# Top-1 choice, capacity count and linear mixture in one block with the decay/MLP chunks

### What is the reference?

```python
# _L3_attn_ref: decay mixer and MLP, sequence by sequence
h2 = residual + out
hn2 = _rmsnorm(h2, norm2_w)
mlp_out = jax.nn.gelu(hn2 @ mlp_w1 + mlp_b1) @ mlp_w2 + mlp_b2
return h2 + mlp_out
...
# _L3_ffn_ref: xt = layernorm(x), T = 4096 tokens, Ee = 8 experts
C = T // Ee
logits = xt @ wg
probs = jax.nn.softmax(logits, axis=-1)
idx = jnp.argmax(probs, axis=-1)
mask = jax.nn.one_hot(idx, Ee, dtype=xt.dtype)
locations = jnp.cumsum(mask, axis=0) - mask          # over all tokens, in order
mask = mask * (locations < C).astype(xt.dtype)
gate = jnp.sum(probs * mask, axis=-1)
...
exp_out = jnp.einsum('ech,efh->ecf', exp_in, W) + b[:, None, :]
out = jnp.einsum('tec,ecf->tf', combine, exp_out)
...
x = x + _L3_attn_ref(_layernorm(x, axis=-1), ...)
x = x + _L3_ffn_ref(_layernorm(x, axis=-1), L3_ffn_wg, L3_ffn_W, L3_ffn_b)
```

### What does the change do?

The four blocks become one. The logits of chunks 0 to 5 are chosen and counted as group 0 inside step 7 of the pipeline, those of chunks 6 and 7 as group 1 between mixture tiles; the count of group 0 is carried to group 1. The tail of chunk 7 (normalise, turn, logits) moves between the first mixture tiles too. Each mixture tile now has separate banks for its low and high experts, its low experts are added by VectorE tile by tile with a drain between them, and GpSimd works on pairs of tiles. Weights and biases are loaded at the head of the block. Choice, prefix count and gates compute the same values as before.

```diff
-def decay_and_mlp(nc, net, d, wg, E, lg):
+def decay_mlp_and_linear(nc, net, d, out):
+    GROUPS = ((0, (B - 2) * TC), ((B - 2) * TC, NT))
+        low_bank, high_bank = (qps, ups[0], aps), (kps, ups[1], small)
...
@@ gpsimd, behind the steps
+            for u in range(NT // 2):
+                pool.wait_ge(scaled, 2 * u + 2)
+                pair = sc[u % 3]
+                nc.gpsimd.tensor_tensor(s2[:, :, :, :], pair[:, :, 0:2, :], pair[:, :, 2:4, :], ALU.add).then_inc(paired, 1)
+                pool.wait_ge(paired, u + 1)
+                nc.gpsimd.tensor_tensor(s1x[:, :, :], s2[:, :, 0, :], s2[:, :, 1, :], ALU.add).then_inc(summed, 1)
+                pool.wait_ge(summed, u + 1)
+                pool.wait_ge(low_added, 2 * u + 2)
+                xt = net.x[:, 2 * u:2 * u + 2, :]
+                nc.gpsimd.tensor_tensor(xt, xt, s1x[:, :, :], ALU.add).then_inc(high_added, 1)
@@ tensor
+            def products(t):
...
+                for q, bank, done in ((1, high_bank, high_ready), (0, low_bank, low_ready)):
+                    if t >= 3:
+                        pe.wait_ge((low_added, scaled)[q], t - 2)
+                    nc.tensor.matmul(bank[t % 3][:, :], net.xT[:, t * P:(t + 1) * P],
+                                     WT[:, HALF * q:HALF * (q + 1), :].rearrange("p e d -> p (e d)"),
+                                     start=True, stop=True).then_inc(done, 1)
...
+                if s == B - 1:
+                    pe.wait_ge(tri_ready, 1)
+                    count(0)
-                if here(s - 1):
+                if here(s - 1) and s < B:
                     turn_third(s - 1)
...
+            turn_gates(0)
+            products(0)
+            add_bias(0)
+            for t in range(1, NT):
+                products(t)
+                c = t // TC + 1
+                if t % TC == 1 and c < B:
+                    turn_gates(c)
+                if t % TC == 3 and c < B:
+                    add_bias(c)
+                if t == 2:
+                    pe.wait_ge(bias_added, 1)
+                    turn_third(B - 1)
+                if t == 4:
+                    logits(B - 1)
+                if t == 8:
+                    count(1)
@@ scalar, behind the steps
+            exponentials(0)
+            keep_gates(0)
+            root_third(B - 1)
+            act.wait_ge(gates_done, 1)
+            for t in range(NT):
+                if t == TC * (B - 2):
+                    act.wait_ge(gates_done, 2)
+                scale_high(t)
+                if t == 2:
+                    copy_third(B - 1)
+                if t == 7:
+                    exponentials(1)
+                if t % TC == 2 and t // TC + 1 < B:
+                    keep_gates(t // TC + 1)
@@ vector
+            def choose(g):
+                v.drain()
+                nc.vector.tensor_reduce(lm[:, part], lg[:, part, :], AX.X, ALU.max)
+                v.drain()
+                tt(sh[:, part, :], lg[:, part, :], bcast(lm[:, part], E), ALU.subtract).then_inc(shifted, 1)
+                tt(eq[:, part, :], lg[:, part, :], bcast(lm[:, part], E), ALU.is_equal)
...
+            def locate(g):
+                v.wait_ge(counted_in, g + 1)
+                nc.vector.tensor_copy(flat(tot[:, part, :]), bank[:, n:2 * n])
+                v.drain()
+                for e in range(E):
+                    nc.vector.tensor_tensor_scan(scan[:, part, e], net.ones[:, 0:b - a], tot[:, part, e], 0.0, ALU.mult, ALU.add)
...
+                v.wait_ge(exped, g + 1)
+                nc.vector.tensor_reduce(lsum[:, part], sh[:, part, :], AX.X, ALU.add)
...
+                tt(gates[:, part, :], loc[:, part, :], bcast(lsum[:, part], E), ALU.mult).then_inc(gates_done, 1)
+                v.drain()
...
+            def add_low(t):
+                v.wait_ge(low_ready, t + 1)
+                xt = net.x[:, t, :]
+                for e in range(HALF):
+                    last = stt(xt, low_bank[t % 3][:, tok(e)], gates[:, t, e:e + 1], xt, ALU.mult, ALU.add)
+                    if e < HALF - 1:
+                        v.drain()
+                last.then_inc(low_added, 1)
...
                 if here(s - 1):
                     add_output(s - 1)
                 if here(s + 1):
                     copy_keys(s + 1)
+                if s == B - 1:
+                    v.wait_ge(iota_ready, 1)
+                    choose(0)
                 if here(s - 1):
                     measure_output(s - 1)
...
+                if s == B - 1:
+                    locate(0)
             for t in range(NT):
+                if t % TC == 0:
+                    add_linear_bias(t // TC)
+                if t == 0:
+                    normal_third(B - 1)
+                add_low(t)
+                if t == 4:
+                    take_logits(B - 1)
+                    choose(1)
+                if t == 8:
+                    locate(1)
...
-def decay_and_linear(nc, net, d, out):
-        r = Router(nc, ctx, "m3", E)
-        decay_and_mlp(nc, net, d, d["L3_ffn_wg"], E, r.lg)
-        renew_semaphores(nc)
-        top1_prob(nc, r, "m3")
-        capacity_by_order(nc, net, r, B * S // E, "m3")
-        moe_linear_products(nc, net, d, r, E, out)
```

More of the change, by code:

```diff
@@ L402, in _ @@
             nc.vector.tensor_tensor(r.gate[:, :, 0], r.gate[:, :, 0], drop[:, :], ALU.add)
[L405 to L429, removed]
 def split3(nc, eng, e, src, dst, rest, drain):
@@ L2365, in decay_and_mlp @@
     EPS_RMS = 1e-6
+    E = d["L3_ffn_b"].shape[0]
+    HALF, CAP = E // 2, float(B * S // E)
+    GROUPS = ((0, (B - 2) * TC), ((B - 2) * TC, NT))
     assert QR <= ST
@@ L2388, in decay_and_mlp @@
         bst, std3, xn3 = two("bst", [TC, 6]), two("std3", [TC]), two("xn3", [TC, D])
+        lg, eq, oh, gates = (p.sb(n, [P, NT, E]) for n in ("lg", "eq", "oh", "gates"))
+        sh, loc, tot, scan = (p.sb(n, [P, NT, E]) for n in ("sh", "loc", "tot", "scan"))
+        lm, li, lsum, carry = p.sb("lm", [P, NT]), p.sb("li", [P, NT]), p.sb("lsum", [P, NT]), p.sb("carry", [P, E])
+        iota, tri = p.sb("iota", [P, NT, E]), p.sb("tri", [P, P])
+        WT, bd, gT = p.sb("WT", [P, E, D]), p.sb("bd", [TC * E, TC, D]), two("gT", [P], TC * E)
+        sc = [p.sb(f"sc{i}", [P, 2, HALF, D]) for i in range(3)]
+        s2, s1x = p.sb("s2", [P, 2, 2, D]), p.sb("s1x", [P, 2, D])
         tps, qps, kps = p.ps("tps"), p.ps("qps"), p.ps("kps")
@@ L2410, in decay_and_mlp @@
             p.sem(n) for n in ("measured", "std3_done", "xn3_done", "x3_turned", "xT_done", "lg_done", "lg_taken"))
+        bias_zeroed, linear_loaded, tri_filled, tri_ready, iota_ready = (
+            p.sem(n) for n in ("bias_zeroed", "linear_loaded", "tri_filled", "tri_ready", "iota_ready"))
+        oh_done, shifted, exped, counted_in, scanned, gates_done = (
+            p.sem(n) for n in ("oh_done", "shifted", "exped", "counted_in", "scanned", "gates_done"))
+        gates_turned, gT_done, bias_ready, bias_added, high_ready, low_ready, low_added, scaled = (
+            p.sem(n) for n in ("gates_turned", "gT_done", "bias_ready", "bias_added", "high_ready", "low_ready", "low_added",
+                               "scaled"))
+        paired, summed, high_added, stored = (p.sem(n) for n in ("paired", "summed", "high_added", "stored"))
         block = ctx.enter_context(nc.Block())
+        low_bank, high_bank = (qps, ups[0], aps), (kps, ups[1], small)
+        ov = out.rearrange("b (t p) d -> p (b t) d", p=P)
         def here(c):
@@ L2442, in _ @@
             sp.dma_start(w2[:, :, :], a("mlp_w2").rearrange("(g f) d -> f g d", f=P)).then_inc(mlp_loaded, 16)
-            sp.dma_start(wr[:, :], wg).then_inc(wr_loaded, 16)
+            sp.dma_start(wr[:, :], d["L3_ffn_wg"]).then_inc(wr_loaded, 16)
+            sp.dma_start(WT[:, :, :], d["L3_ffn_W"]).then_inc(linear_loaded, 16)
+            sp.wait_ge(bias_zeroed, 1)
+            for k in range(TC):
+                sp.dma_start(bd[E * k:E * (k + 1), k, :], d["L3_ffn_b"]).then_inc(linear_loaded, 16)
+            for c in range(B):
+                sp.wait_ge(high_added, TC // 2 * (c + 1))
+                sp.dma_start(ov[:, tiles(c), :], net.x[:, tiles(c), :]).then_inc(stored, 16)
+            sp.wait_ge(stored, 16 * B)
         @block.gpsimd
@@ L2492, in _ @@
                                     base=SUB - 1, pattern=[[SUB, NB], [0, R]], channel_multiplier=-1).then_inc(tab_ready, 1)
+            nc.gpsimd.iota(iota[:, :, :], pattern=[[0, NT], [1, E]], base=0, channel_multiplier=0, **io).then_inc(iota_ready, 1)
             pool.wait_ge(pb_loaded, 32)
@@ L2501, in _ @@
                     add_residual(s + 1)
+                if s == 0:
+                    nc.gpsimd.memset(tri[:, :], 1.0).then_inc(tri_filled, 1)
+                    pool.wait_ge(tri_filled, 1)
+                    nc.gpsimd.affine_select(out=tri[:, :], in_=tri[:, :], compare_op=ALU.is_ge, fill=0.0, base=-1,
+                                            pattern=[[1, P]], channel_multiplier=-1).then_inc(tri_ready, 1)
```

(149 more changed lines are left out.)

### What did one profiled run look like?

One profiled execution on the slowest core, in us unless ns is written; L12 is line 12 of the kernel. 1 busy time (PEld: TensorE's weight loads), 2 busy tenths in 40 slices (PEclk: granted clock), 3 DMA queues, 4 the chain that ended last, 5 costly groups with the idle time before them and its releaser, 6 DMA issues. The chain is left out here.

```text
span 1606.3 us, 21908 instructions
## 1 busy us (share of the span) xinstructions
PE 1293.9 (81%) x6692; PEld 720.0 (45%) x6692; DVE 1022.1 (64%) x2759; ACT 800.9 (50%) x1604; POOL 543.6 (34%) x717
## 2 busy tenths in 40 slices
PE   5899999999994238925689989956999995899497
PEld 1233333333322228912355556543666664677232
DVE  7778888888834655626878784323566654566355
ACT  2467777776773004526655544212554543566244
POOL 3342344233110024367355452410221113242066
PEclk7799999999997559965699999975999997899799
DMA  5111111111106202210223323411113130000001
GB/s 150 53 51 40 42 51 44 42 48 47 35 1 176 47 13 59 54 35 20 44 53 71 54 54 70 91 35 56 60 57 109 61 106 20 1 1 1 14 21 33
DMA packets 80774, 81.15 MB, mean 51 GB/s; under 512 B 19899, under 2 KB 64139, under 8 KB 80659
## 3 DMA queue, kind: packets, MB, share of 16 engines
q1 hardware_dynamic: 77327, 74.06, 17.5%
q0 software_dynamic: 2304, 4.72, 1.3%
q10 hardware_dynamic: 1028, 0.98, 0.2%
HBM read 64.32 MB, written 13.92 MB: 49 GB/s over the span
## 5 line engine op out<-in xcount | busy, mean ns | idle before, releaser
L960 DVE TENSOR_REDUCE a_nm<-a_aps 128x1 f32<-128x512 f32 x512 | 333.6, 687 | 74.6 <-PE a_aps L725 74.5
L924 ACT ACTIVATE a_prob<-a_sps 128x512 f32<-128x512 f32 x512 | 271.1, 597 | 114.3 <-PE a_sps L737 113.6
L725 PE MATMUL a_aps<-a_K,a_Q 96*128 96x512 bf16 x512 | 194.9, 401 | 12.3 <-DMA a_K<-k_parts 12.1
L737 PE MATMUL a_sps<-a_Q,a_K 99*128 99x512 bf16 x512 | 156.1, 384 | 1.2 <-ACT a_prob L924 1.2
L1429 POOL TENSOR_TENSOR p_h<-p_sl,p_t 128x512 f32<-128x512 f32 x72 | 105.6, 1485 | 143.1 <-ACT p_sl L1569 55.2
L746 PE MATMUL a_ops<-a_prob,a_Vg 128*32 128x512 f32 x1024 | 137.5, 611 | 0.0
L725 PEld LDWEIGHTS a_aps<-a_K,a_Q 96*128 96x128 bf16 x512 | 50.2, 98 | 139.8 <-DVE a_nm L960 90.0
L1569 ACT ACTIVATE p_sl<-p_up_a 128x512 f32<-128x512 f32 x72 | 42.9, 597 | 112.8 <-PE p_up_b L1459 112.8
L1955 POOL TENSOR_TENSOR c_h<-c_h,c_G 128x512 f32<-128x512 f32 x24 | 31.8, 1328 | 180.7 <-ACT c_h L2141 180.7
L434 POOL CAST a_ms<-a_mr 16x128 bf16<-16x128 f32 x32 | 9.0, 282 | 242.4 <-ACT a_mr L882 242.4
L1459 PE MATMUL p_up_b<-x_normT,p1w_w 128*128 128x512 f32 x144 | 76.4, 613 | 8.1 <-DVE p_t L1677 8.0
(11 more groups left out here) (526 smaller groups left out, 2676.8 us busy)
## 6 DMA issues: line engine op xcount, KB each, us to landing
p_G<-gates_by_expert SPq DMA_DIRECT2D x32, 512.0 KB
c_G<-choice_rows SPq DMA_DIRECT2D x32, 512.0 KB, 6.4
a_Q<-q_parts SPq DMA_DIRECT2D x192, 32.0 KB
a_K<-k_parts SPq DMA_DIRECT2D x31, 96.0 KB
q_parts<-a_partsq SPq DMA_DIRECT2D x7, 384.0 KB, 2.8
k_parts<-a_partsk SPq DMA_DIRECT2D x7, 384.0 KB, 2.8
token_outputs<-m0e_y SPq DMA_DIRECT2D x40, 64.0 KB, 1.5
m0w_w<-in_L_ffn_W SPq DMA_DIRECT2D x1, 2048.0 KB, 8.7
```

Source lines behind the costliest of these rows:

```text
L725: nc.tensor.matmul(aps[n % 3][:, :], Q[0:MAX, head, q * P:(q + 1) * P], K[0:MAX, head, :], start=True, stop=True).then_inc(a_ready, 1)
L737: nc.tensor.matmul(sps[(NS * u + k) % 3][:, :], K[0:KB, head, k % TC * P:(k % TC + 1) * P], Q[0:KB, head, :], start=True, stop=True).then_ ...
L924: nc.scalar.activation(prob[u % 2][:, k // TC, k % TC, :], sps[n % 3][:, :], ACT.Exp).then_inc(p_done, 1)
L960: nc.vector.tensor_reduce(nm[u % 2][:, s:s + 1], aps[n % 3][:, :], AX.X, ALU.max, negate=True).then_inc(a_used, 1)
```

### How long did it take before?

| | |
|---|---|
| time, median of 3 runs | 1598.77 us (1598.38 to 1604.21) |
| the profiled execution | 1608.24 us, its span 1606.3 us |
| TensorE busy | 1293.9 us (81%) |
| VectorE busy | 1022.1 us (64%) |
| ScalarE busy | 800.9 us (50%) |
| GpSimd busy | 543.6 us (34%) |
| mixture products on TensorE (L2962) | 128 passes, 62.6 us, 628 ns each |
| mixture adds on VectorE (L3012) | 128, 39.0 us, 346 ns each |
| mixture scalings on ScalarE (L2994) | 128, 36.6 us, 368 ns each |

### Faster or slower?

The edit saved 1.5% of the run time.

| | before | after |
|---|---|---|
| median | 1601.07 us (1598.38 to 1604.21, 4 runs) | 1576.96 us (1574.53 to 1577.91, 4 runs) |
| ratio, 95% interval | | 0.9845 [0.9825, 0.9866] |
| the profiled execution, its span | 1608.24 us, 1606.3 us | 1576.58 us, 1574.8 us |

A forecast was written before the change was run, and what follows sets the result against it. It took a serial chain on a nearly idle TensorE to bound the stretch before the mixture, and TensorE to pace the mixture. 22 + 7 - 3.5 - 1 = 24.5 us less gave 1574 us, range 1564 to 1585.

The forecast's parts named there:

- TensorE sets the pace of the mixture, 8.2 us a chunk instead of 9.16: Mixture: TensorE needs 8.2 us a chunk, VectorE 7.6; 1 us saved on each of about seven chunks, 7 us.
- First low add 22 us earlier: Between last MLP chunk and mixture: gates at about 1502.5, first low add near 1508 instead of 1530.24, 22 us earlier.
- I charge the earlier choice ... 2.5 us: Step 7: six operations of about 0.4 us delay chunk 6's measuring and so the last GELUs, 2.5 us.
- Group 1 and chunk 7's tail cost 3 to 4 us between the tiles: Mixture: choice and count about 5 us on VectorE, tail about 2 us on TensorE, giving back 3 to 4 us.
- 1.7 us a tile: VectorE in the mixture: four adds of 0.35 us, each with a 0.08 us drain gap, 1.7 us per tile.
- GpSimd's pairs lengthen the end by 1 us: End of the kernel: paired sums on GpSimd lengthen the very end by 1 us.
- The clock might halve in the mixture, 1617 us: Mixture: TensorE at about half clock, eight passes 6.34 instead of 3.65 us, over 43 us more, about 1617; slower given 0.03.
- The predicted sum, 24.5 us: Whole kernel: 22 + 7 - 3.5 - 1 = 24.5 us less.

### Why the prediction held, and where its terms were off

The change makes the kernel 24.1 us faster (medians 1601.07 and 1576.96 us), and this has two large causes and two small ones. They are read from the stretch between the add of chunk 6's MLP output and the end of the span, one trace for each kernel: 121.2 us before, 97.4 changed.

- VectorE's low adds made tile by tile. As the only edit to the kernel before, this brought 121.2 to 112.0, 9.2 us less, and the median from 1602.77 to 1591.13 us.
- Choosing and counting 24 tiles ahead of chunk 7, and running chunk 7's tail between mixture tiles: 8.5 us. The changed kernel with one group of 32 tiles behind chunk 7 took 105.9, and 1586.27 us in all. The 8.5 are net of a loss that a later place of the choice avoids: with that, the stretch was 90.6 and the median 1571.44 us, 5.5 under the changed kernel.
- Weights and biases loaded early: 3.6 us in the trace (117.6 with this alone). The times, 1600.13 against 1602.06 us, can't show it.
- The rest of joining the blocks: 2.7 us in the traces. The old blocks with early loads and the whole new form of the mixture took 108.6, the joined block with one group 105.9. Their medians, 1586.98 and 1586.27 us, don't show it. In the old blocks the choice and count waited for tables that GpSimd filled only then.

The terms of the prediction:

- *TensorE sets the pace of the mixture, 8.2 us a chunk instead of 9.16.* Right: 8.23 us, at a granted clock of 1.00. The prediction took this from the counts of passes, without naming what had held TensorE back; with tile by tile adds alone it was 8.23 as well, so it was VectorE's taking of two tiles at a time, whose banks came back together at the end of 2.66 us of adds. Another 2.2 to 2.5 us came off the mixture's start, since its first adds no longer wait for the second tile.
- *First low add 22 us earlier.* It was 18.3 (45.1 less 26.8 us after the output add). This is the step that failed, in its first term: "I charge the earlier choice ... 2.5 us". With that choice put behind the third normalisation instead, the stretch up to the first low add was 6.8 us shorter (20.0 against 26.8), so the term was 6.8 and not 2.5. The rest of that sum was near: without the charge it gives 20.4 us (1508 less 1485.1 less 2.5), and 20.0 was measured. The direct delay was as predicted, 2.4 us to the GELUs. What was missed is its effect on TensorE: its pause grew from 1.4 to 3.7 us, its granted clock then fell to 0.50, and the last up products, the count and the turns ran at half speed. The output add of chunk 7 came 5.1 us later. Then the clock fell to 0.50 again, and the first product of the mixture took 1.92 us for two passes, where with the later choice it took 1.08; the stretch behind the output add was 1.7 longer (6.9 against 5.2). TensorE paused 2.2 us ahead of that product in both kernels, and only the one that had been at half clock shortly before fell, so the length of a pause alone doesn't tell; why it fell stays open. By the Trainium skill, page "TensorE: Matmul & The Clock Gate", Part 1, the throttled state is the default and activity releases it; the changed kernel's trace agrees, with 0.50 behind the pause and 1.00 again once TensorE had been busy.
- *Group 1 and chunk 7's tail cost 3 to 4 us between the tiles.* Too high: the low adds' stretch is 66.3 us with them and 65.2 with one group, 1.1 us. It is 1.9 against the 64.4 of the old blocks with early loads and the new form, since with one group the second tile comes late behind first products at half clock. And VectorE's part was larger than the 5 us charged: 2.5 us for the choice and 4.7 for the count (1512.70 to 1515.21, 1522.25 to 1526.95). The prediction gave VectorE 1.7 us a tile, with a drain gap behind each of the four adds; the tiles start 1.54 us apart (1504.25, 1505.79, 1507.33), because the last add of a tile has no drain behind it. So VectorE had more slack than it was given.
- *GpSimd's pairs lengthen the end by 1 us.* Wrong sign in sum: from the last low add to the end it is 4.3 us instead of 4.8. The cost itself was there. From ScalarE's last scaling to GpSimd's last add it is 2.9 us with pairs (1569.20 to 1572.14), and 2.0 in the kernel before with tile by tile adds and GpSimd's old form (1582.37 to 1584.34). But in the new form ScalarE starts as soon as the high half of a tile is there, so its last scaling ends 1.35 us ahead of the last low add instead of 0.5, and the pairs' cost is hidden. The 4.8 held another wait, for VectorE's interleaved pair, which went with the tile by tile adds: 4.2 with these alone. GpSimd's first sum behind the last scaling, with pairs and without:

```profile
1569.28 1.26 POOL L2515 TENSOR_TENSOR d_s<-d_sc 128x512 f32<-128x512 f32 x1 [0.56 <-ACT d_sc L2794]
...
1582.56 0.72 POOL L3022 TENSOR_TENSOR m3e_s<-m3e_sc 128x256 f32<-128x256 f32 x1
```

- *The clock might halve in the mixture, 1617 us.* It didn't. The first products ran at 0.50 in both kernels, behind a pause; from 1502 us, ahead of the first low add, to 1568 us the windows of the changed kernel show 1.00, and those of the kernel before from 1530 to 1600.

The predicted sum, 24.5 us, came so near to 24.1 by luck, because the errors offset: 3.7 us too much up to the first low add, and about 1.5 too little each in the mixture and at its end.

### What carries over to other kernels?

A consumer that takes buffers in pairs gives them back in pairs: with three buffers and a producer that needs 1.8 us each, single tiles with drains beat an interleaved pair by 0.93 us in every four tiles, though VectorE itself is busier (1026.3 us over the program against 1022.1). When work is moved ahead into a pipeline step, place it behind what feeds the other engines; 2.4 us on VectorE in the wrong place cost 6.8, because the pause it made also halved TensorE's clock. Dropping the boundaries between blocks was the small part, 2.7 us; what paid for the join was the work that it let run ahead, 8.5 us as placed and 15.3 with the choice in its later place (105.9 less 90.6). Measure each part of such a change alone before keeping its complexity.

### What did the runs show of the hardware?

Two operations of VectorE with two inputs in SBUF stretched while GpSimd was adding. Timeline of the changed kernel around the choice and the count of group 1:

```profile
1513.71 0.23 DVE L2966 SCALAR_TENSOR_TENSOR d_eq<-d_eq,d_iota 128x64 f32<-128x64 f32 x1
1513.94 1.26 POOL L2515 TENSOR_TENSOR d_s<-d_sc 128x512 f32<-128x512 f32 x1 [2.60 <-ACT d_sc L2794]
...
1514.31 0.98 DVE L2970 TENSOR_TENSOR d_oh<-d_eq,d_li 128x64 f32<-128x64 f32 x1
...
1522.54 2.39 DVE L2979 TENSOR_TENSOR_SCAN d_scan<-ones_sq,d_tot 128x8 f32<-128x8 f32 x8
...
1522.62 1.31 POOL L2515 TENSOR_TENSOR d_s<-d_sc 128x512 f32<-128x512 f32 x1 [1.73 <-ACT d_sc L2794]
```

The comparison that makes `d_oh` from 64 columns took 0.98 us and ended 0.1 us behind GpSimd's add, where its neighbour of the same size took 0.23. Eight scans took 2.39 us here and 1.0 in step 7, though each was a third as long. One scan alone took 1.25 us of it, in this kernel and again with the later choice. The Trainium skill, page "GPSIMD Engine Reference", section 1, has GpSimd's SBUF interfaces shared with VectorE, with contention for VectorE instructions with two SBUF inputs; both rows agree. No run takes GpSimd's adds away. Together that is about 1.8 us of VectorE's time in the mixture (0.98 less 0.23, and 1.25 less the 0.16 of the shortest scan), and most of it was to spare: the whole stretch of the low adds grew by 1.1 us against one group.

A function-table load of ScalarE took 1.28 us and began 0.01 us behind the operation before it (1482.21 plus 0.30, then 1482.52), the GELU 0.02 behind the load. The Trainium skill, page "ScalarE: Activation LUTs", section "What ACT_TABLE_LOAD costs", has 1283 ns for the load, which agrees, and a drain of 1380 ns with it, which isn't seen in these rows: the switch cost 1.28 us in all here.
